# A transformer block kernel: the order and the helpers of the first batch's opening stage rebuilt

## What was changed

In the first batch's stage: `x` arrives in two single tiles on two queues; `bn_aggr` replaces six small operations per layernorm; the power-of-two scales come from a product with a matrix of ones in place of a transpose, a reduction and a second product that spreads the result; `b3d`, the three scales and `bo` are spread by DMA; the positions' products go ahead of three quarters of the `wvo` products; the causal mask is added to squared z differences in place of distances; the `w0` bits are combined on VectorE as 16-bit pairs into a code that ScalarE and GpSimd then scale; and 10 of 19 `keep_warm` products of this stage remain. Positions of batch 0 with bias, which nothing reads, are no longer made.

```diff
-            sp.dma_start(x_in[:, 0:NT // 2, :], tokens(x, 0)[:, 0:NT // 2, :]).then_inc(half_loaded, 16)
+            sp.dma_start(x_in[:, 0:1, :], tokens(x, 0)[:, 0:1, :]).then_inc(tile_loaded[0], 16)
             sp.dma_start(wo_rows[:, :, :], wo.rearrange("(c p) d -> p c d", p=P)).then_inc(wo_loaded, 16)
             sp.dma_start(wv_rows[:, :, :], wv.rearrange("(c p) d -> p c d", p=P)).then_inc(wv_loaded, 16)
-            sp.dma_start(x_in[:, NT // 2:, :], tokens(x, 0)[:, NT // 2:, :]).then_inc(x_loaded, 16)
             sp.dma_start(k0_bits[:, :, :], k0.rearrange("(c p) f -> p c f", p=P)).then_inc(k0_loaded, 16)
-            sp.dma_start(bo_row[:, :], bo.rearrange("(a d) -> a d", a=1)).then_inc(bo_loaded, 16)
-            load_keep(0)
+            sp.dma_start(x_in[:, HT:, :], tokens(x, 0)[:, HT:, :]).then_inc(x_loaded, 16)
+            sp.dma_start(bo_wide[:, :], spread(bo)).then_inc(bo_loaded, 16)
             for half in range(2):
                 rows = slice(half * NF // 2, (half + 1) * NF // 2)
                 sp.dma_start(k1_bits[:, rows, :], k1.rearrange("(c p) f -> p c f", p=P)[:, rows, :])\
                     .then_inc(k1_loaded[half], 16)
+            load_keep(0)
...
+            def first_mask_of_squares():
+
+                pool.wait_ge(causal_made, 2)
+                pool.wait_ge(first_z_squares_done, HT)
+                for t in range(HT):
+                    at = first_block_at(t, t)
+                    blocks = square[:, COORDS - 1, at:at + P]
+                    nc.gpsimd.tensor_tensor(blocks, blocks, causal_squared[:, :], ALU.add).then_inc(masked, 1)
 
...
+            def w0_tile(c):
+
+                act.wait_ge(w0_coded, 1)
+                act.wait_ge(factors_made, 4)
+                nc.scalar.activation(w0[:, c, :], w0_code[:, c, :], ACT.Identity, bias=w_factors[:, 3:4],
+                                     scale=w_factors[:, 0:1]).then_inc(w0_made, 1)
+
+            def wvo_hi(c):
+
+                act.wait_ge(wvo_summed, c + 1)
+                act.wait_ge(powers_known, 4)
+                nc.scalar.activation(wvo[:, 0, c, 0:D], fbank[1 + c][:, 0:D], ACT.Copy, scale=factors[:, 0, 0:1])\
+                    .then_inc(weights_hi_made, 1)
...
+            act.dma_start(x_in[:, 1:HT, :], tokens(x, 0)[:, 1:HT, :]).then_inc(tile_loaded[1], 16)
             act.dma_start(small_rows[0:COORDS * ND, :], w3d.rearrange("c (a p) -> (c a) p", p=P))\
                 .then_inc(w3d_loaded, 16)
...
+                act.dma_start(scales[:, j:j + 1], spread(scale)).then_inc(rows_loaded, 16)
+            act.dma_start(b3d_wide, spread(b3d)).then_inc(rows_loaded, 16)
...
-            act.wait_ge(k0_loaded, 16)
-            act.wait_ge(factors_made, 3)
-            w0_minus_tile(0)
-            act.wait_ge(powers_known, 1)
+            act.wait_ge(powers_known, 2)
             for c in AXES:
                 first_squares(0, c)
-            act.wait_ge(powers_known, 2)
-            for c in range(ND):
-
-                act.wait_ge(wvo_summed, c + 1)
-                nc.scalar.activation(wvo[:, 0, c, 0:D], fbank[1 + c][:, 0:D], ACT.Copy, scale=factors[:, 0, 0:1])\
-                    .then_inc(weights_hi_made, 1)
+            wvo_hi(0)
             first_distance(0)
             first_exponent(0)
             first_probs_high(0)
             v_hi(0, 0)
             v_hi(0, 1)
-            first_xn1_hi(1)
+            late_xn1_hi()
+            w0_tile(0)
             w1_tile(1)
             w1_tile(3)
             first_squares(1, 0)
...
+            def averages(stats, norm, averaged, tiles):
+
+                for t in tiles:
+                    nc.vector.bn_aggr(norm[:, t, :], stats[:, t, :]).then_inc(averaged, 1)
...
+            def variance(norm, ve, ve_done, at=slice(0, NT)):
+
+                nc.vector.tensor_scalar(ve[:, at], norm[:, at, 1], XN_SCALE ** -2, EPS * XN_SCALE ** -2,
+                                        ALU.mult, ALU.add).then_inc(ve_done, 1)
...
-            def w0_tile(c):
-
-                if c == 0:
-                    dve.wait_ge(w0_minus_made, 1)
-                else:
-                    dve.wait_ge(w0_scaled, 1)
-                nc.vector.scalar_tensor_tensor(out=w0[:, c, :], in0=k0_bits[:, c, :], scalar=w_factors[:, 0:1],
-                                               in1=w0_minus[:, c, :], op0=ALU.mult, op1=ALU.subtract)\
-                    .then_inc(w0_made, 1)
+            def code_w0():
+
+                dve.wait_ge(k0_loaded, 16)
+                nc.vector.scalar_tensor_tensor(out=w0_code[:, :, :].bitcast(U16), in0=k0_bits[:, 0:ND, :].bitcast(U16),
+                                               scalar=BYTES, in1=k0_bits[:, ND:, :].bitcast(U16),
+                                               op0=ALU.add, op1=ALU.subtract).then_inc(w0_coded, 1)
...
-                        .then_inc(power_steps, 1)
-                dve.wait_ge(power_steps, at + 2)
+                dve.wait_ge(bounds_summed, 2 - j)
+                row = bounds[:, j:j + 1]
+                up, down = factors[:, j, 0:1], factors[:, j, 1:2]
+                at = (1 - j) * 3
+                bank = mbank[0] if j == 0 else coord_bank[2]
+                nc.vector.tensor_scalar(row, bank[:, 0:1], TINY, None, ALU.max).then_inc(power_steps, 1)
...
-                nc.vector.tensor_scalar(up, up, W_SCALE / D if j == 0 else W_SCALE, None, ALU.mult)
-                nc.vector.tensor_scalar(down, down, D / V_SCALE if j == 0 else 1.0 / (XN_SCALE * W_SCALE), None,
-                                        ALU.mult).then_inc(power_steps, 1)
-
-            def take_factors(j):
-                dve.wait_ge(powers_spread, 2 - j)
-                bank = mbank[0] if j == 0 else coord_bank[2]
-                nc.vector.tensor_copy(factors[:, j, :], bank[:, 2 * P:2 * P + 2]).then_inc(powers_known, 1)
-
-
-
-            nc.vector.memset(ones_row[:, :], 1.0).then_inc(ones_made, 1)
+                dve.wait_ge(power_steps, at + 3)
+                nc.vector.tensor_scalar(up, up, W_SCALE / ND if j == 0 else W_SCALE, None, ALU.mult)\
+                    .then_inc(powers_known, 1)
+                nc.vector.tensor_scalar(down, down, ND / V_SCALE if j == 0 else 1.0 / (XN_SCALE * W_SCALE), None,
+                                        ALU.mult).then_inc(powers_known, 1)
+
+            def wvo_lo(c):
+
+                dve.wait_ge(weights_hi_made, c + 1)
+                nc.vector.scalar_tensor_tensor(out=wvo[:, 1, c, 0:D], in0=fbank[1 + c][:, 0:D],
+                                               scalar=factors[:, 0, 0:1], in1=wvo[:, 0, c, 0:D],
+                                               op0=ALU.mult, op1=ALU.subtract).then_inc(wvo_made, 1)
+
+
...
+            def largest_of(j, rows):
                 nc.vector.tensor_reduce(largest[:, j:j + 1], rows[:, :, :].rearrange("p c d -> p (c d)"), AX_X, ALU.max,
                                         apply_absolute_value=True).then_inc(largest_found, 1)
 
-            largest_of(0, wo_rows, wo_loaded)
-            dve.wait_ge(small_turned, 2)
-            nc.vector.tensor_copy(small_cols[:, SMALL:], mbank[1][:, 0:COORDS + 3]).then_inc(small_made, 1)
-            dve.wait_ge(small_made, 2)
+            first_xn1_lo()
+            dve.wait_ge(wo_t_made, ND)
+            largest_of(0, wo_t)
+            first_pos_neg(0)
+            dve.wait_ge(wv_loaded, 16)
+            largest_of(1, wv_rows)
+            dve.wait_ge(largest_found, 3)
+            nc.vector.tensor_tensor(largest_product[:, :], largest[:, 0:1], largest[:, 1:2], ALU.mult)\
+                .then_inc(largest_found, 1)
+            ln1_stats(0, range(HT, NT))
+            first_ln1_var(1)
+            powers_of(0)
+            first_sum_zx()
+            first_sum_zxy()
+            wvo_lo(0)
+            dve.wait_ge(rows_loaded, 4 * 16)
             nc.vector.tensor_scalar(signs[:, :], scales[:, 0:2], 0.0, 2.0, ALU.is_ge, ALU.mult).then_inc(signs_made, 1)
+            code_w0()
             dve.wait_ge(signs_made, 1)
             nc.vector.tensor_scalar(signs[:, :], signs[:, :], -1.0, None, ALU.add).then_inc(signs_made, 1)
             dve.wait_ge(signs_made, 2)
@@ -1249,30 +1315,20 @@
                 .then_inc(factors_made, 1)
             nc.vector.tensor_scalar(w_factors[:, 2:3], signs[:, 1:2], -W1_SCALE, None, ALU.mult)\
                 .then_inc(factors_made, 1)
-            first_xn1_lo(0)
-            largest_of(1, wv_rows, wv_loaded)
-            first_pos_neg(0)
-            first_positions(0)
-            ln1_stats(0, range(HT, NT))
-            first_ln1_var(1)
-            powers_of(0)
-            take_factors(0)
-            first_sum_xy(0)
-            first_sum_xyz(0)
-            for c in range(ND):
-
-                dve.wait_ge(weights_hi_made, c + 1)
-                nc.vector.scalar_tensor_tensor(out=wvo[:, 1, c, 0:D], in0=fbank[1 + c][:, 0:D],
-                                               scalar=factors[:, 0, 0:1], in1=wvo[:, 0, c, 0:D],
```

(187 more changed lines are left out.)

148 lines of the change are left out of this document (59 added, 89 removed).

## The computation

```python
def _L0_attn_ref(x, wq, bq, wk, bk, wv, bv, wo, bo, w3d, b3d):
    V = (x @ wv.T + bv).reshape(B, S, H, hd).transpose(0, 2, 1, 3)
    pos = x @ w3d.T + b3d
    scores = -_pairwise_l2(pos)[:, None] / hd ** 0.5
    attn = softmax(where(causal, -inf, scores))
    out = einsum('bhqk,bhkd->bhqd', attn, V).transpose(0, 2, 1, 3).reshape(B, S, D)
    return out @ wo.T + bo

def _L0_ffn_ref(x, k0, k1, k2, s0, s1, s2):   # _conn_dense(k, x) = x @ where(k, 1, -1)
    h = concatenate([x, -x], axis=-1)
    h = relu(s0 * _conn_dense(k0, h)) * 2      # 512 -> 1024
    h = relu(s1 * _conn_dense(k1, h)) * 2      # 1024 -> 1024
    return s2 * _conn_dense(k2, h)             # 1024 -> 256

x = x + _L0_attn_ref(_layernorm(x), ...)
x = x + _L0_ffn_ref(_layernorm(x), ...)
```

## Where the time went without the edit

| what | value |
|---|---|
| median of three runs | 417.08 us |
| the profiled execution's own time | 416.69 us |
| its span in the trace | 414.9 us |
| PE busy | 406.7 us (98%) |
| DVE, ACT, POOL busy | 292.7, 207.1, 69.6 us |
| granted TensorE clock, mean | 0.999 |
| chain that ended last | PE 88%, DVE 4%, DMA 3%, POOL 2% |

### Its profile

The page is one execution under the profiler, slowest core; times in us unless marked ns, Lnnn a source line. Parts: engine busy times, 40 slices in busy tenths (PEclk is TensorE's granted clock), DMA queues, the critical chain, the costliest instruction groups (busy, mean ns, idle before and its releaser), DMA issues.

```text
span 414.9 us, 7249 instructions
## 1 busy us (share of the span) xinstructions
PE 406.7 (98%) x2547; PEld 247.5 (60%) x2547; DVE 292.7 (71%) x699; ACT 207.1 (50%) x339; POOL 69.6 (17%) x102
## 2 busy tenths in 40 slices
PE   7989999999999999999999999999999999999997
PEld 4667888854458445574457545574456644574446
DVE  5788997888875888658966788747895675644122
ACT  3788469248613693237912595226922577123110
POOL 2874311200230020300211011300203001000000
PEclk9999999999999999999999999999999999999999
DMA  7400642222044413045034312154032230041001
GB/s 244 136 2 2 134 149 59 69 66 88 22 82 127 106 46 101 1 126 152 0 101 115 90 74 68 33 127 143 9 101 48 39 142 2 1 103 51 0 2 51
DMA packets 46861, 31.23 MB, mean 75 GB/s; under 512 B 30577, under 2 KB 44922, under 8 KB 46842
## 3 DMA queue, kind: packets, MB, share of 16 engines
q1 hardware_dynamic: 46818, 30.98, 27.2%
q10 hardware_dynamic: 24, 0.00, 0.0%
HBM read 16.26 MB, written 4.24 MB: 49 GB/s over the span
## 4 chain that ended last, share of the span: by engine, by line
PE 88%; DVE 4%; DMA 3%; POOL 2%; issue 1%; ACT 1%; DVEq 0%; ACTq 0%; POOLq 0%
PE fbank L1600 58%; PE fbank L1624 12%; PE mbank L1572 6%; PE fbank L1532 5%; PE mbank L1466 3%; DMA coords_wide<-coords_dram 2%; PE fbank L1555 1%; POOL w L478 1%; ACT square L599 1%; DMA x_in<-L_attn_x_dram 1%; PE fbank L1466 1%; DMA coords_dram<-pos 1%; PE mbank L1500 1%; DVE xn L882 1%; PE fbank L1654 0%
## 5 line engine op out<-in xcount | busy, mean ns | idle before, releaser
L1600 PE MATMUL fbank<-r,w 128*128 128x512 f16 x896 | 196.5, 379 | 0.0
L1600 PEld LDWEIGHTS fbank<-r,w 128*128 128x128 f16 x896 | 87.7, 98 | 103.1
L702 ACT ACTIVATE r<-fbank 128x512 f16<-128x512 f32 x112 | 66.3, 593 | 111.8 <-PE fbank L1600 111.8
L1131 DVE SCALAR_TENSOR_TENSOR r<-fbank,r 128x512 f16<-128x512 f32 x112 | 76.6, 689 | 50.6 <-ACT r L702 50.6
L1624 PE MATMUL fbank<-w,r 128*128 128x256 f16 x448 | 52.7, 273 | 0.1
L1600 PE MATMUL fbank<-h_t,w 128*128 128x512 f16 x224 | 49.5, 379 | 0.0
L1624 PEld LDWEIGHTS fbank<-w,r 128*128 128x128 f16 x448 | 43.3, 98 | 8.3 <-DVE r L1131 1.8
L660 ACT ACTIVATE square<-coords_wide,pos_neg 128x128 f32<-128x128 f32 (+3 forms) x56 | 36.6, 729 | 7.9 <-DMA coords_wide<-coords_dram 7.9
L486 POOL TENSOR_TENSOR dist<-dist,causal 128x128 f32<-128x128 f32 x28 | 11.9, 456 | 165.0 <-ACT dist L666 165.0
L1600 PEld LDWEIGHTS fbank<-h_t,w 128*128 128x128 f16 x224 | 21.8, 98 | 25.1 <-DVE h_t L1087 0.2
L1532 PE MATMUL fbank<-r,w 128*128 128x256 f16 x256 | 29.3, 273 | 0.2
(11 more groups left out here) (166 smaller groups left out, 440.2 us busy)
## 6 DMA issues: line engine op xcount, KB each, us to landing
coords_wide<-coords_dram SPq DMA_DIRECT2D x7, 768.0 KB, 5.3
x_keep<-L_attn_x_dram SPq DMA_DIRECT2D x8, 512.0 KB, 3.8
x_cur<-x_new SPq DMA_DIRECT2D x8, 512.0 KB, 2.9
out_dram<-y SPq DMA_DIRECT2D x15, 256.0 KB, 2.5
x_in<-L_attn_x_dram SPq DMA_DIRECT2D x7, 512.0 KB, 3.8
k_bits<-L_ffn_k_dram SPq DMA_DIRECT2D x3, 512.0 KB, 8.7
x_in<-L_attn_x_dram SPq DMA_DIRECT2D x2, 256.0 KB, 4.7
wo_rows<-L_attn_wo_dram SPq DMA_DIRECT2D x1, 256.0 KB, 3.2
```

The source lines that it names most:

```text
L702: nc.scalar.activation(r[:, 0, use % NF, :], fbank[use % FBANKS][:, :], ACT.Relu)\
L1131: nc.vector.scalar_tensor_tensor(out=r[:, 1, use % NF, :], in0=fbank[use % FBANKS][:, :], scalar=0.0, in1=r[:, 0, use % NF, :], op0=ALU.ma ...
L1600: last = nc.tensor.matmul(fbank[use % FBANKS][:, :], weights[:, k, m * P:(m + 1) * P], moving, start=(k == 0 and part == 0), stop=(k == k_ ...
```

## Measured

The edit cost 0.99% of the run time.

The changed kernel takes 421.09 us (420.16 to 422.24) against 417.23 us for the kernel before, a ratio of 1.0099 with a 95% interval of 1.0072 to 1.0126: about 4 us slower. Its profiled execution took 421.84 us, with a span of 420.0 us.

The account below looks back on a forecast made before the run. It took a chain of small steps before 28.62 us to bound the kernel. The first layer starting 0.5 to 1.4 us earlier, plus a few tenths, summed to about 1.3 us less: 415.8 us, range 413.2 to 418.2.

Parts of the forecast that it names:

- GpSimd's `w1` tiles: Near the first layer: these tiles and the shorter second layernorm were to give a few tenths of a microsecond more.
- `wvo` ready at 17.0 to 17.9 us: Ahead of the values: both halves of `wvo` ready then, against 16.75 us before, with VectorE doing `code_w0` before the second.
- the first attention product: After the values, whose last parts were expected at 19 to 20.2 us: about 1 us earlier than 21.2.
- The terms behind the code: VectorE ahead of the second `wvo` half: code pass like the old 1.27 us, factors some 0.6, both parts 0.87.
- Earlier `x` with a shorter layernorm: Score side, before the exponent: earlier `x` and `bn_aggr` were to remove about 1 us.
- earlier positions: Score side: positions placed ahead of most `wvo` products were to remove another 1 us.
- the mask's part: Score side: the mask was to leave the path between distance and exponent; no separate size given.
- near 16: Score side: the exponent, at 18.62 us before, was to come near 16 us, without then setting the end.
- The forecast's rival, at 418.5 us: TensorE idles 2 to 3 us before the values, drops to its slow level, loses about 2 us; slower had chance 0.21.
- ScalarE did not decide: After the first attention product ScalarE was to decide, taking a `w0` tile (1.15 us before) between values and `h_t`.
- the forecast's 0.5 to 1.4 us: Start of the first layer, 28.62 us before: claimed to come this much earlier.

## Looking back

### Why the prediction was wrong

The forecast was 415.8 us, faster by about 1.3 us, in a range of 413.2 to 418.2 us. The changed kernel took 421.09 us against 417.23 us.

**The main cause is the removal of one wait.** The forecast counted GpSimd's `w1` tiles, which turn the `k1` bits into weights, as part of a gain of a few tenths of a microsecond; let go earlier, they cost about 3.5. In the kernel before, GpSimd began its last three `w1` tiles only after VectorE had normalized the two tiles for the network. The change drops that wait. Then each of the two normalizations runs beside a `w1` tile and takes about 1.3 us instead of 0.41, the pair 2.52 instead of 0.73 us, on the path to the first layer. TensorE, idle meanwhile, falls to its slow level, and the first layer's 32 products take 5.26 instead of 3.70 us. With the wait put back alone, the changed kernel took 417.21 us, 1.0016 times the kernel before [0.9993, 1.0040] against 1.0099 [1.0072, 1.0126] without it. With the wait alone taken out of the kernel before, that one went from 416.98 to 419.14 us, 1.0054 [1.0027, 1.0080]. The forecast looked at these tiles only as work that would now finish sooner ("a few tenths more"); it put a minus where a plus belonged, as it never asked what else runs when an engine is let go earlier. The wait is not all: with it put back, the first layer still started at 30.59 us against 28.62 before the change, as the values were still late and slow (below).

**Two parts of that cost.** With the wait still out but TensorE kept busy through the pause, the first layer started as late as ever (32.77 us) but its products took 3.70 us, and the kernel took 419.34 us, 1.0060 [1.0037, 1.0082] times the kernel before. By these ratios, whose intervals overlap, the slow level accounts for about 1.6 us and the stretched normalizations for the rest, about 1.9 us, of the 3.5 (0.0083 of 417) that the wait brings back; the traces, one execution each, give 1.56 us for the products and 1.79 for the normalizations. How many products the slow level catches varies: with the same stretch they took 5.26 us in the changed kernel, but 4.11 in the kernel before without the wait and 3.94 in the changed kernel with VectorE's order changed.

**The weights for the values.** The forecast saw that VectorE builds the `w0` code ahead of the second half of `wvo`, had `wvo` ready at 17.0 to 17.9 us and the first attention product about 1 us before the old 21.20. `wvo` was ready at 19.3, and that product came at 23.14. The terms behind the code were about right: the code pass took 1.21 us where 1.27 was put in, the factors after it 0.64 where some 0.6 was, both parts of that half 1.00 where 0.87 was. What failed lies ahead of it. Earlier `x` with a shorter layernorm and earlier positions were to bring about 1 us each, without a row for either; the distance started at 16.18 us against 15.99 before. Only the mask's part came: from the end of the distance to the exponent it took 1.32 instead of 2.11 us (what is left is a table load of 1.28 us on ScalarE). So the exponent came at 18.02 us against 18.62, where the forecast had "near 16".

One reason is the second half of `x`. It is now loaded behind `k0` as well and landed 10.2 us after its issue, where it took 6.3 before; VectorE stood idle for 1.66 us until it came, with the scales and the sums of squares queued behind. No run moved that transfer on purpose. But in the trace with the wait, VectorE's order and the fillers all put right, it landed after 8.1 us and VectorE did not wait for it; there the exponent came at 17.05, and VectorE waited 0.85 us for TensorE's product for the scales instead. So the transfer explains about 1 us of the miss at the exponent at most, and the rest stays open.

With VectorE's order alone changed, all of `wvo` ahead of the code, the values started at 17.08 us against 19.37 and the kernel took 418.85 us, 1.0059 [1.0032, 1.0086]; its interval overlaps that of the changed kernel a little. Of these 2.29 us only 1.38 reached the first layer. GpSimd's `w0` tile gets its factors later then and stands ahead of `x_biased`, which cost a wait of 0.82 us.

**The clock ahead of the values.** The forecast's rival, at 418.5 us, was that TensorE would idle there for 2 to 3 us without its filler products and drop to the slow level, for a loss of about 2 us. It did drop: idle for 3.82 us, a granted clock of 0.87 from 15 to 28.6 us, and 12 products in 2.74 us against 1.48. The Trainium skill, "TensorE: Matmul & The Clock Gate", section "What's actually happening", says that the clock is set by how busy TensorE has recently been; the trace agrees, as 14 filler products in that pause gave 1.49 us for the same 12 and a granted clock of 0.99. But this was not the main cause: with those fillers alone the kernel still took 419.86 us, 1.0086 [1.0054, 1.0118].

**ScalarE did not decide.** The forecast had it late with `h_t`, because of its new `w0` tile. In the trace it stood idle for 1.76 us ahead of `h_t`, waiting for TensorE's transposes.

**What the rest of the change is worth.** With the wait, VectorE's order and 7 filler products all put right, the first layer started at 27.92 us, 0.70 us earlier than before the change. That is inside the forecast's 0.5 to 1.4 us, but with some luck: it is one execution, with the early `x` named above. The kernel took 416.12 us, 1.0004 [0.9973, 1.0035], so a gain at the end is not shown.

### What to carry to other kernels

A wait that looks like a needless order between two engines may keep them apart: before taking it out, list what the freed engine will run and beside which work on the path it lands. In a rebuilt opening stage, check the order of each engine's list against the path that ends last, since one pass of 1.2 us for a later consumer delays everything queued behind it. And a pause on TensorE can cost twice, once as the wait and once in the products after it.

### What the hardware showed that was not expected

VectorE's normalization (float32 from SBUF to SBUF, two scalars for each partition) takes 0.41 us alone and 1.29 to 1.31 us beside a GpSimd `w1` tile, which itself takes about 1.21 us (3.62 us for three). So each normalization loses about the time of most of a tile, and it ends 0.15 us after the tile. The Trainium skill, "SBUF — State Buffer", section "Who interferes with whom", says that such VectorE operations can need a pair of ports shared with GpSimd, and that the one which starts first holds it for its whole instruction while the other blocks. The trace of these normalizations agrees: in the changed kernel GpSimd started 0.04 us ahead of the first one (28.68 against 28.72 us), and in the kernel before without the wait it was the same (26.17 against 26.21 us), with the same 2.51 us.

Another pair in the changed kernel does not fit that rule by its recorded starts, which are rough on GpSimd. GpSimd began a normalization of its own at 16.41 us, 0.12 us ahead of VectorE's `w0` code pass (two operands from SBUF) at 16.53. Yet the pass took 1.21 us and GpSimd's normalization 2.27 us; with the code pass moved to a later place the two took 1.22 and 1.21 us. So the start times in a trace do not tell which of two such operations will be stretched; their lengths do. Which ports are used was not measured here.
